# Token tiles of 128 instead of 98 in the FFN down projection of a ViT block, with left-over tokens gathered into one tile

**Trace summary.** How to read it: one execution, slowest core, us unless ns; L and a number is a source line. 1 busy time by engine, 2 the same in 40 slices (tenths; PEclk the granted TensorE clock), 3 DMA queues, 4 the chain that set the end, 5 groups by cost and what they waited for, 6 DMA issues and landing times.

```text
span 205.4 us, 3841 instructions
## 1 busy us (share of the span) xinstructions
PE 191.1 (93%) x1411; PEld 141.8 (69%) x1411; DVE 165.3 (80%) x397; ACT 136.1 (66%) x216; POOL 112.9 (55%) x79
## 2 busy tenths in 40 slices
PE   7897998799999989999999999899999999999990
PEld 2565566456556765666577558499888996997990
DVE  4367948887797899869999799999998999636533
ACT  0586999851659987993769799845966346915600
POOL 4002448659009896999969975857597331201010
PEclk9999999699999999999999999999999999999999
DMA  6999999970000000000000000000020002001102
GB/s 213 282 268 271 311 387 226 218 144 3 0 3 0 0 0 3 0 0 5 0 0 2 3 2 0 0 3 2 3 78 0 3 9 72 0 0 51 31 2 78
DMA packets 15835, 13.72 MB, mean 67 GB/s; under 512 B 10133, under 2 KB 14633, under 8 KB 15817
## 3 DMA queue, kind: packets, MB, share of 16 engines
q1 hardware_dynamic: 15520, 13.42, 24.6%
q10 hardware_dynamic: 296, 0.06, 0.2%
HBM read 9.47 MB, written 1.61 MB: 54 GB/s over the span
## 4 chain that ended last, share of the span: by engine, by line
PE 69%; DMA 9%; ACT 8%; DVE 5%; SPq 3%; issue 3%; POOL 1%; DVEq 0%; ACTq 0%
PE pair L1461 16%; PE pair L1590 14%; PE pair L1404 10%; PE pair L1569 8%; DMA arena<-in_x_dram 6%; PE pair L1580 5%; PE pair L1553 4%; PE pair L1415 4%; PE pair L1421 3%; DMA x_l<-arena 3%; SPq L401 3%; PE pair L1503 2%; DVE arena L1099 2%; DVE arena L1061 1%; ACT ring_T L631 1%
## 5 line engine op out<-in xcount | busy, mean ns | idle before, releaser
L1099 DVE TENSOR_TENSOR_SCAN arena<-inside,arena 128x784 f32<-128x784 f32 x16 | 33.1, 2083 | 0.0
L1461 PE MATMUL pair<-x_h,aw_h 128*128 128x392 f16 x88 | 29.3, 333 | 0.7 <-ACT x_l L721 0.7
L1590 PE MATMUL pair<-dnT,arena 128*98 128x256 f16 x256 | 29.8, 273 | 0.0
L1461 PE MATMUL pair<-x_h,aw_l 128*128 128x392 f16 x88 | 29.3, 332 | 0.0
L1461 PE MATMUL pair<-x_l,aw_h 128*128 128x392 f16 x88 | 29.2, 332 | 0.0
L1590 PEld LDWEIGHTS pair<-dnT,arena 128*98 128x98 f16 x256 | 28.0, 124 | 0.6
L1404 PE MATMUL pair<-x_h,tokw_hl 128*128 128x392 f16 x96 | 26.4, 343 | 2.0 <-DMA x_l<-arena 2.0
L487 POOL TENSOR_TENSOR arena<-arena,table 128x784 f32<-128x784 f32 x8 | 18.9, 2367 | 15.6 <-DVE arena L1099 15.6
L1569 PE MATMUL pair<-x_h,upT 128*128 128x392 f16 x64 | 21.1, 329 | 0.7 <-DVE kvg L1088 0.6
L1569 PE MATMUL pair<-x_l,upT 128*128 128x392 f16 x64 | 21.1, 329 | 0.0
L769 ACT ACTIVATE pair<-pair 128x784 f32<-128x784 f32 x16 | 13.0, 815 | 11.0 <-PE pair L1569 11.0
(11 more groups left out here) (194 smaller groups left out, 476.7 us busy)
## 6 DMA issues: line engine op xcount, KB each, us to landing
arena<-in_x_dram SPq DMA_DIRECT2D x6, 784.0 KB, 7.5
out_dram<-aw_f SPq DMA_DIRECT2D x8, 196.0 KB
up_f<-in_L_ffn_w_up_dram SPq DMA_DIRECT2D x1, 1024.0 KB, 10.1
dn_f<-in_L_ffn_w_down_dram SPq DMA_DIRECT2D x1, 1024.0 KB, 12.1
tokw_f<-in_L_tok_W_dram SPq DMA_DIRECT2D x1, 768.0 KB, 4.4
aw_f<-in_L_attn_Wg_dram SPq DMA_DIRECT2D x1, 512.0 KB, 7.8
aw_f<-in_L_attn_Wpv_dram SPq DMA_DIRECT2D x1, 256.0 KB, 7.2
aw_f<-in_L_attn_Wk_dram SPq DMA_DIRECT2D x1, 256.0 KB, 8.0
```

The costliest lines, as they stand in the source:

```text
L1099: nc.vector.tensor_tensor_scan(m, inside[:, :], u, 0.0, ALU.mult, ALU.add).then_inc(done, 1)
L1461: ins = mm(images(o), w[:, at:at + 128], v, start=(n == 0), stop=(n == total - 1))
L1590: ins = mm(tiles(DOWN_AT[g])[:, t, :], ghl[:, f, a, t * TT:(t + 1) * TT], dnT[:, f, :], start=(f == 0 and a == 0 and t % 2 == 0), stop=(f ...
```

**Old kernel.**

- median of 3 runs: 206.39 us
- the profiled execution: 207.13 us, span 205.4 us
- TensorE matmuls, busy: 191.1 us, 93%
- VectorE, busy: 165.3 us, 80%
- ScalarE, busy: 136.1 us, 66%
- GpSimd, busy: 112.9 us, 55%
- last matmul ends, last output written: 200.7 us, 202.4 us

**Reference program.**

```python
# 32 images, 49 tokens each (1568 tokens), D = 256, d_ff = 1024
h = patches(x) @ tok_W.T + b                       # token embedding, K = 768
h = h + attn(layernorm(h))                         # cumulative-sum attention; attn(x) returns x + ...

def _ternary_linear(x, w):
    alpha = mean(abs(w))
    w_t = sign(w) * (abs(w) > 0.5 * alpha)
    rms = sqrt(sum(x * x, axis=-1)) / sqrt(x.shape[-1])
    return (x / (rms + 1e-8)) @ w_t.T

def ffn(x):
    g = gelu(_ternary_linear(x, w_up))             # [tokens, 1024]
    return _ternary_linear(g, w_down)              # [tokens, 256]

out = h + ffn(layernorm(h))
```

**Patch.** Down projection, sums of squares and outputs of a group go in 3 tiles of 128 tokens. The 8 tokens left over in each group are copied by ScalarE into a buffer `rem`; those of all four groups form one tile of 32 tokens, which is worked with the last group. For the last group the copies are made in four pieces, and TensorE waits for them. The residual is moved from tiles of 98 to tiles of 128 by DMAs within SBUF, seven per group. The last group's stores are three kinds: two tiles, one tile, and four stores of 8 rows. The masks and factors are sized for 128 partitions. The instruction order on TensorE, VectorE, ScalarE and GpSimd and the assignment of the PSUM pairs are changed through the whole kernel (not shown but for the end of TensorE's list), and two of TensorE's filler stretches at the start have other sizes.

```diff
+    NW = TG // 128
+    REM = TG - NW * 128
+    NR = G * REM
...
+        rem_out = aw_f[0:NR, 2 * NW * D:(2 * NW + 1) * D]
+        rem = aw_f[:, (2 * NW + 1) * D:(2 * NW + 1) * D + FC * NR].bitcast(F16).rearrange("p (f s t) -> p f s t", f=FC, s=2)
+        res_wide = [dn_f[:, i * NW * D:(i + 1) * NW * D] for i in range(2)]
+        rem_res = dn_f[0:NR, 2 * NW * D:(2 * NW + 1) * D]
...
+        def wide_order(g, q):
+            last = range(NW, wide_tiles(g))
+            return [0, 1, 2, *last] if q == 0 else [0, 1, *last, 2]
...
+            def move_residual(g):
+                sp.wait_ge(h2_done, g + 1)
+                sp.wait_ge(tern_done, 2)
+                if g >= 2:
+                    sp.wait_ge(out_done, 2 * (g - 1))
+                cuts = sorted({t * TT for t in range(NT)} | {t * 128 for t in range(NW + 1)} | {TG})
+                for a, e in zip(cuts, cuts[1:]):
+                    src = res[g][a % TT:a % TT + e - a, a // TT * D:(a // TT + 1) * D]
+                    if a < NW * 128:
+                        sp.dma_start(res_wide[g % 2][a % 128:a % 128 + e - a, a // 128 * D:(a // 128 + 1) * D],
+                                     src).then_inc(res_moved[g % 2], 16)
+                    else:
+                        sp.dma_start(rem_res[g * REM:(g + 1) * REM, :], src).then_inc(rem_moved, 16)
+
+            def store(g, k):
+                sp.wait_ge(out_done, 2 * g + k + 1)
...
+                else:
+                    for i in range(G):
+                        sp.dma_start(out_v[i][NW * 128:TG, :], rem_out[i * REM:(i + 1) * REM, :]).then_inc(rem_stored, 16)
...
+            def last_remainders(g, q):
+                act.wait_ge(g_rest, NQ * g + q + 1)
+                f = slice(2 * q, 2 * q + 2)
+                nc.scalar.activation(rem[:, f, :, g * REM:(g + 1) * REM].rearrange("p f s t -> p (f s) t"),
+                                     ghl[:, f, :, NW * 128:TG].rearrange("p f s t -> p (f s) t"),
+                                     ACT.Copy).then_inc(rem_copied, 1)
...
             def outputs(g, k):
...
-                for t in range(2 * k, 2 * k + 2):
-                    ins = nc.vector.scalar_tensor_tensor(out=out_ring[g % 2][:, t * D:(t + 1) * D],
-                                                         in0=tiles(DOWN_AT[g])[:, t, :], scalar=sf[:, g, t:t + 1],
-                                                         in1=res[g][:, t * D:(t + 1) * D], op0=ALU.mult, op1=ALU.add)
+                dve.wait_ge(res_moved[g % 2], 96 * (g // 2 + 1))
+                if k == 2:
+                    dve.wait_ge(rem_moved, 16 * G)
+                    ins = nc.vector.scalar_tensor_tensor(out=rem_out, in0=wide(DOWN_AT[g])[0:NR, NW, :],
+                                                         scalar=sf[0:NR, g, NW:NW + 1], in1=rem_res, op0=ALU.mult,
+                                                         op1=ALU.add)
+                else:
+                    for t in ((0, 1), (2,))[k]:
+                        ins = nc.vector.scalar_tensor_tensor(out=out_ring[g % 2][:, t * D:(t + 1) * D],
+                                                             in0=wide(DOWN_AT[g])[:, t, :], scalar=sf[:, g, t:t + 1],
+                                                             in1=res_wide[g % 2][:, t * D:(t + 1) * D], op0=ALU.mult,
+                                                             op1=ALU.add)
...
             def ffn_down(g, q):
                 pe.wait_ge(g_rest, NQ * g + q + 1)
                 pe.wait_ge(ternT_done, 4)
-                for t in range(NT):
+                if g == G - 1:
+                    pe.wait_ge(rem_copied, g + q + 1)
+                for t in wide_order(g, q):
+                    n = 128 if t < NW else NR
                     for f in (2 * q, 2 * q + 1):
+                        v = ghl[:, f, :, t * 128:(t + 1) * 128] if t < NW else rem[:, f, :, :]
                         for a in range(2):
-                            ins = mm(tiles(DOWN_AT[g])[:, t, :], ghl[:, f, a, t * TT:(t + 1) * TT], dnT[:, f, :],
+                            ins = mm(wide(DOWN_AT[g])[0:n, t, :], v[:, a, :], dnT[:, f, :],
                                      start=(f == 0 and a == 0 and t % 2 == 0),
-                                     stop=(f == FC - 1 and a == 1 and t % 2 == 1))
+                                     stop=(f == FC - 1 and a == 1 and t in (1, 2)))
...
+            ffn_up(3, 1)
             pe.wait_ge(ss_done, 3)
-            ffn_up(3, 1)
             ffn_up(3, 2)
+            pe.wait_ge(g_rest, 13)
+            ffn_up(3, 3)
             pe.wait_ge(out_done, 6)
-            ffn_up(3, 3)
+            gram(3, (0,))
+            pe.wait_ge(g_rest, 14)
             ffn_down(3, 0)
-            pe.wait_ge(g_rest, 14)
-            gram(3, (0,))
+            gram(3, (1,))
             ffn_down(3, 1)
-            gram(3, (1,))
             gram(3, (2,))
             gram(3, (3,))
             ffn_down(3, 2)
```

More of the change, by code:

```diff
@@ L87, in vit_block_program @@
         aw_f = sb("aw_f", [128, NSLOT * 256])
-        out_ring = [aw_f[0:TT, i * NT * D:(i + 1) * NT * D] for i in range(2)]
+        out_ring = [aw_f[:, i * NW * D:(i + 1) * NW * D] for i in range(2)]
+        rem_out = aw_f[0:NR, 2 * NW * D:(2 * NW + 1) * D]
+        rem = aw_f[:, (2 * NW + 1) * D:(2 * NW + 1) * D + FC * NR].bitcast(F16).rearrange("p (f s t) -> p f s t", f=FC, s=2)
         aw_h = sb("aw_h", [128, NSLOT * 256], F16)
@@ L174, in vit_block_program @@
         kvw = sb("kvw", [TT, G, NT])
[L175 to L178, removed]
+        junk = sb("junk", [128, 2, 128])
+        ss = sb("ss", [128, G, NW + 1])
+        sr = sb("sr", [128, G, NW + 1, 2])
+        sf = sb("sf", [128, G, NW + 1])
         x_loaded = [sem(f"x_loaded{i}") for i in range(C)]
@@ L279, in vit_block_program @@
         out_done = sem("out_done")
+        res_moved = [sem(f"res_moved{i}") for i in range(2)]
+        rem_moved = sem("rem_moved")
+        rem_copied = sem("rem_copied")
+        rem_stored = sem("rem_stored")
         x_split = [sem(f"x_split{i}") for i in range(C)]
@@ L365, in vit_block_program @@
-        LOGIT_AT = (P67[:, 0, :], P01[:, 0, :], P45[:, 0, :], P23[:, 0, :])
-        UP_AT = ((P23, P45, P67, P01), (P67, P23, P45, P67), (P45, P23, P01, P67), (P01, P23, P67, P45))
+        TABLE_AT = P67[:, 1, :]
+        BIAS_AT = P23
+        THR_AT = (P67[:, 0, :], P01[:, 0, :])
+        TERN_AT = (P01[:, 0, :], P01[:, 0, :], P45[:, 0, :], P45[:, 0, :])
+        X_AT = (P67, P23, P45, P67, P23, P45)
+        EMBED_AT = (P01, P23, P67, P23)
+        HT_AT = (P45, P01, P01, P67)
+        X1_AT = (P45, P67, P01, P23)
@@ new lines, in vit_block_program @@
+        G1_AT = (P45, P45, P23, P01)
+        KEY_AT = (P01, P67, P23, P23)
+        PV_AT = (P45, P67, P01, P45)
+        KV_AT = (P67, P45, P67, P45)
+        POS_AT = (P45, P67, P01, P01)
+        KVT_AT = (P01, P01, P67, P67)
+        Z_AT = (P01, P01, P01, P45)
+        WO_AT = (P01, P01, P01, P45)
+        X2_AT = (P67, P67, P67, P01)
+        GRAM_AT = (P23, P23, P23, P67)
+        DOWN_AT = (P45, P01, P67, P45)
+        BH_AT = (P45[:, 0, :], P01[:, 1, :], P45[:, 1, :], P23[:, 1, :])
+        GATE_AT = (P45[:, 1, :], P23[:, 0, :], P45[:, 1, :], P23[:, 1, :])
@@ L410, in _ @@
+            move_residual(0)
+            move_residual(1)
+            move_residual(2)
+            store(0, 0)
+            store(0, 1)
+            store(1, 0)
+            store(1, 1)
+            move_residual(3)
+            store(2, 0)
+            store(2, 1)
+            store(3, 0)
+            store(3, 1)
+            store(3, 2)
             for i in range(2):
                 sp.wait_ge(out_stored[i], 32 * G // 2)
+            sp.wait_ge(rem_stored, 16 * G)
         N_VEC = 13
@@ L798, in _ @@
             scale_weights(0)
+            weight_heads(0)
+            h_bias(0)
+            h_bias(1)
             scale_weights(1)
             scale_weights(2)
[L801 to L805, removed]
             weight_sums(0)
-            weight_heads(3)
             weight_sums(1)
             normalise_h(0)
+            weight_heads(1)
             normalise_h(1)
+            weight_heads(2)
             x1_heads(0)
             ternary_copies(0, 0)
+            weight_heads(3)
             h_bias(2)
+            ternary_copies(0, 1)
             gelu_g1(0, 0)
@@ L816, in _ @@
             h_bias(3)
+            tanh_key(0)
             gelu_bh(0)
+            key_magnitudes(0)
             gates(0)
-            tanh_key(0)
-            key_magnitudes(0)
+            key_sines(0)
+            ternary_copies(1, 0)
             x1_heads(1)
-            key_sines(0)
             normalise_h(2)
             exps(0)
-            ternary_copies(0, 1)
-            ternary_copies(1, 0)
             ternary_copies(1, 1)
[L828 to L832, removed]
+            tanh_key(1)
             scale_pos(0)
-            tanh_key(1)
-            denominator_squares(0)
             x1_heads(2)
```

(221 more changed lines are left out.)

274 lines of the change are left out of this document (119 added, 155 removed).

**Forecast.** The prediction took TensorE to bound the kernel from 130 us to the last matmul, VectorE almost level. Its terms, -5.6 + 0.3 + 1.3 + 0.3 = -3.7 us, gave 202.7 us, range 200.0 to 205.8.

**Effect.** New time over old: 1.0401, so slower.

The kernel after took 215.82 us (median of 4 runs, 212.8 to 216.03) against 206.22 us before: ratio 1.0401, 95% interval 1.0277 to 1.0525. It is slower by 4%, where 1.8% faster was forecast. Its four executions had a mean granted clock of 0.956 to 0.980; the profiled one (216.03 us, clock 0.965, span 214.1 us) is the longest and is left out of the ratio, as is every execution more than 1.5% above the fastest of its kernel, so that a ratio is not the quotient of the medians beside it.

What follows compares the result with a forecast made beforehand.

Steps and rivals of the forecast that it cites:

- The order of instructions and the PSUM assignment: On every engine: the changed instruction order and PSUM buffers were booked at zero, with a spread of 2 us.
- 48 matmuls less are 5.6 us less: Down projection: 208 matmuls for 256, each still 0.116 us, take 5.6 us less.
- Loads of 128 columns are no slower: TensorE's weight loads: those of 128 tokens should not be slower; full 128-column loads show 99 ns, those of 98 show 124.
- The products of squares stay at 11.6 us: Products of squares on TensorE: 96 of 256 columns and 8 narrow ones come to 11.6 us, so no gain.
- Left-over copies and moved residual are off the path: ScalarE copies and residual DMAs: off the path, except that the last two rounds of matmuls wait about 0.3 us.
- VectorE saves 1.5 us: VectorE: three outputs at 0.42 us each and three sums fall away, some 1.5 us, so it follows most of the way.
- The longer end, 1.3 us: End of the kernel: four stores for gathered rows, behind one for the third tile, add 1.3 us.
- Saved matmul time counts, but for 0.3 us, as TensorE sets the pace of the FFN stage: From 130 us to the last matmul: TensorE bounds; 0.3 us is taken back for VectorE being nearly level.
- The way to a loss that the prediction named: Between 130 and 170 us: TensorE waits for VectorE, saved time turns into waits, only the longer end remains, 207.5 us.

**Why the prediction was wrong.**

The forecast was 202.7 us, 1.8% faster; the kernel takes 215.8 us, 4% slower.

The main cause of the outcome is the new order of instructions with its fillers and PSUM assignment, 3.4% of loss by itself, and not the tiles of 128. The kernel before with these lists and this assignment and nothing of the tiling took 213.87 us (ratio 1.0336), and the tiling with the old lists took 206.87 us (0.9970). Within the order, the largest piece that was isolated is one filler stretch (dummy matmuls that keep the clock up) at the start: 11 of them placed behind TensorE's wait for the embedding weights instead of 8 ahead of it. Putting that back alone took the kernel after from a ratio of 1.0401 to 1.0142, and putting it into the kernel before alone cost 1.92%, 4.0 us. Whether the rest comes from the order or from the PSUM assignment was not separated.

- **The order of instructions and the PSUM assignment, booked at zero with a spread of 2 us.** This is the step that failed. The whole diff, though not the cut of it that is shown, moves TensorE's wait for the embedding weights ahead of a filler stretch and of the first transposes, and the page before has the embedding and the transfers ahead of it on the chain. The sum had no term for this. Ahead of the wait 8 fillers took 1.89 us in which TensorE would have stood anyway; behind it 11 took 4.21 us in which the transposes could have run, and the first embedding matmul started 3.8 us later for it (19.9 for 16.1 us). They also ran largely at the lower clock level (granted clock 0.60), 0.38 us for each instead of 0.24, after TensorE had stood 3.8 us.
- **The same step, in the attention stage.** From the last embedding matmul to the first up matmul the kernel after needs 80.4 us for 74.8. In the profiled execution about 3 us of it is clock: TensorE stands 1.15, 1.13 and 1.41 us for VectorE's and ScalarE's results between 69.5 and 76.5 us, and from 76 to 82.7 us its clock is 0.50. With 16 dummy matmuls in these gaps the clock stayed at 1.00 and the stage took 77.3 us; the kernel's time fell from a ratio of 1.0401 to 1.0277, with intervals that overlap. The Trainium skill, "TensorE: Matmul & The Clock Gate", section "What's actually happening", says that the clock gate passes half or all of the pulses by how busy the array has lately been; the traces agree, with matmuls of 392 columns at 0.53 us behind the gaps and 0.33 us elsewhere. But with the start put back the same gaps, 3.8 us sooner, left the clock at 1.00 and the stage at 77.3 us, so the gaps by themselves do not bring it on.
- **The rest of that stage, 2.5 us, was not isolated.** The traces bound one candidate. The 16 cumulative sums on VectorE take 33.1 us before and 38.7 us after, 33.1 us in every kernel with the old lists and 36.5 to 38.9 us in every one with the new; in those of them that start ahead of the first up matmul the difference is 2.7 us (13 sums, 27.8 and 30.5 us). They lengthen where they meet products of GpSimd, as shown below. That this sets the length of the stage is argued from the sizes alone.
- **48 matmuls less are 5.6 us less.** Oversized, it was 4.1 to 4.3 us: down products go from 29.8 to 25.5 us (25.7 with the old lists). Each one left out saves the pace in a run of matmuls of 256 columns, 0.109 us or 5.2 us for 48, and not the average of 0.116 us. Part of the rest went into a cost that was not in the sum: every change between a tile of 128 tokens and the tile of 32 leaves TensorE's weight load idle for 0.21 us, about 0.1 us more than the usual pace. The last 32 down matmuls take 3.93 us with the left-over tile among them and 3.51 us before.
- **Loads of 128 columns are no slower.** Right: 98 ns for 124.
- **The products of squares stay at 11.6 us.** Undersized: 12.7 to 12.9 us, 0.12 us for each wide one and 0.9 us for the eight narrow ones.
- **Left-over copies and moved residual are off the path.** Right: in the kernel with the tiling alone, TensorE waits for neither in the whole FFN stage (from the first up matmul on), so that the 0.3 us booked for the last copies were not there, and the tiling as a whole costs nothing.
- **VectorE saves 1.5 us.** About right: with the tiling alone its busy time fell from 165.3 to 163.7 us.
- **The longer end, 1.3 us.** Oversized: from the last matmul to the end of the span it is 5.1 us with the tiling alone and 4.8 us in the kernel after, for 4.7 us. The first stores are issued while VectorE still works, and the four small ones follow at about 0.35 us each.
- **Saved matmul time counts, but for 0.3 us, as TensorE sets the pace of the FFN stage.** This failed too. With 45 down matmuls left out of the kernel before and nothing else touched, 4.9 us of matmuls brought 2.4 us. With the tiling alone, TensorE worked 2.9 us less between 126 and 200 us and the stage became 0.2 us shorter. The same rows that said that TensorE was full also said that VectorE was 97% and 95% full beside it. The way to a loss that the prediction named, TensorE waiting for VectorE there, did eat the gain, but it did not make the loss: from the first up matmul to the last matmul it is 74.0 us after and 73.7 before.

**What to carry to other kernels.**

When a diff changes a stage and reorders everything besides, the reordering needs a price of its own: look for waits and fillers that moved against each other on the chain, the start first. A filler belongs ahead of the wait that it is to bridge; behind it, it is work on the path, and here the clock that it was to keep had already fallen (0.60 while it ran). Where two engines are full side by side, relief of one can be worth half of its time or less (2.4 us of 4.9 here); measure it by leaving the work out before building a better version.

**What the runs showed of the hardware.**

A cumulative sum of 128x784 on VectorE takes 1.78 us by itself and up to 4.70 us beside GpSimd's instructions on operands in SBUF. The longest one of the kernel after, GpSimd's instructions beside it (start us, us, engine, line, operation):

```profile
153.68 4.70 DVE L1179 TENSOR_TENSOR_SCAN arena<-inside,arena 128x784 f32<-128x784 f32 x1
...
152.40 1.84 POOL L547 TENSOR_TENSOR arena<-arena 128x784 f32<-128x784 f32 x1
154.20 0.86 POOL L574 TENSOR_TENSOR sr<-ss,half_wide 128x3 f32<-128x3 f32 x1
155.03 1.70 POOL L552 TENSOR_TENSOR arena<-arena,key_c 128x784 f32<-128x784 f32 x1
```

GpSimd is at work from 152.4 to 156.7 us; the sum ends at 158.4 us, 1.7 us after that, which is its own length. Where the sum starts first it keeps its 1.78 us and GpSimd's instruction is the longer one: a power of 98x4 elements takes 1.0 us alone and 2.43 us when it starts 0.2 us into a sum. The Trainium skill, "SBUF — State Buffer", section "SBUF: two separate sides", says that a VectorE instruction with two inputs in SBUF and a GpSimd instruction that reads SBUF share a pair of ports as an exclusive lock, held for the whole instruction by whichever starts first. The traces agree in both directions, and this sum stood behind three of GpSimd's instructions in a row. What the lock costs this kernel in the end was not tried by itself.

The same idle time does not always bring on the low clock: gaps of 1.15, 1.13 and 1.41 us in 7 us were followed by a clock of 0.50 in the kernel after (from 76 us) and by 1.00 in the one with the start put back, where they came 3.8 us sooner.
